# One transposing DMA for each set of queries or keys, a branch per engine at the end, and another order of the work on batch 1

## The edit

Each set is turned by one `dma_start_transpose` instead of one for each tile of 128 tokens; the tiles for it lie in one run of `12 * 32` columns per tile. Norms of later rounds are due three lots behind the set's update instead of six. Batch 1's squares move from ScalarE to GpSimd; its sum stands ahead of the statistics of rows 4 to 7, its guess ahead of their guess, and its refinement and split in lot 0. Some projections and tasks of the feed-forward part take other lots. TensorE turns own groups 0 and 1 ahead of lot 0. At the end every engine loads the flag and branches for itself, with a hint set at the place where it begins to wait for the flag; before, the flag was loaded behind the block and an `If` followed.

```diff
-PROJECT_AT = {2: 1, 3: 3, 4: 12, 5: 19, 6: 26, 7: 28}
-OWN_AT = {('r', 0): 4, ('x', 0): 31, ('lr', 0): 32, ('lg', 0): 34, ('lg', 1): 35, ('f', 0): 37, ('h', 0): 38, ('f', 1): 39, ('h', 1): 40, ('f', 2): 41, ('h', 2): 45, ('f', 3): 46, ('h', 3): 48, ('rs', 0): 49}
+PROJECT_AT = {2: 1, 3: 3, 4: 12, 5: 21, 6: 25, 7: 29}
+OWN_AT = {('r', 0): 7, ('x', 0): 32, ('lr', 0): 33, ('lg', 0): 34, ('lg', 1): 35, ('f', 0): 38, ('h', 0): 39, ('f', 1): 40, ('h', 1): 41, ('f', 2): 46, ('h', 2): 48, ('f', 3): 49, ('h', 3): 50, ('rs', 0): 51}
...
-NORMS_AT, NORMED = ordered(3, 6)
+NORMS_AT, NORMED = ordered(3, 3)
...
+        def learn(eng):
+            hints.append((eng, eng.mark_branch_hint_location()))
+            eng.wait_ge(decided, 1)
+            eng.reg_load(failed[eng.engine], flag[0:1, 0:1])
...
+        def split_slots(steps, v, b, values, keys):
+            ...
+            steps.done(eng.tensor_copy(high, values.unsqueeze(3).to_broadcast([P, QT, heads_of(b), 2, CD])))
+            steps.wait()
+            return eng.tensor_tensor(low, values, high[:, :, :, 0, :], ALU.subtract)
...
             def turn_queries(qi):
                 r, b = QUERIES[qi]
-                groups = GQ if b == 0 else GO
                 sp.wait_ge(q_split, qi + 1)
-                for q in range(QT):
-                    at = q * heads_of(b) * SLOT
-                    sp.dma_start_transpose(queries_of(r, b)[:, :, q * P:(q + 1) * P],
-                                           s_q[:, qi % QBUF, at:at + groups * P])\
-                      .then_inc(q_turned[qi % QBUF], 16)
+                sp.dma_start_transpose(later_queries(r, b), s_q[:, qi % QBUF, 0:QT * (GO if b else GQ) * P])\
+                  .then_inc(q_turned[qi % QBUF], 16)
             def turn_keys(b):
                 sp.wait_ge(k_split, b)
-                for q in range(QT):
-                    ...
+                sp.dma_start_transpose(k_oth[:, b - 1], s_k[:, (b - 1) % KBUF, :]).then_inc(k_turned[(b - 1) % KBUF], 16)
...
+            learn(sp)
             sp.wait_ge(y_stored, 16)
... (VectorE)
-            split_queries(2, 4)
             copy_own(1)
             evict_values(0)
             evict_values(1)
+            split_queries(2, 4)
+            variance((0, 1))
             row_stats(2)
...
-                steps.done(dve.scalar_tensor_tensor(flag[:, :], flags[:, 3:4], flags[:, 4:5], flags[:, 6:7], ALU.is_lt,
-                                                    ALU.max))
-                steps.wait()
+                dve.scalar_tensor_tensor(flag[:, :], flags[:, 3:4], flags[:, 4:5], flags[:, 6:7], ALU.is_lt,
+                                         ALU.max).then_inc(decided, 1)
...
                 if i == 0:
-                    variance((0, 1))
-                    refined_rows(2)
-                if i == 1:
-                    copy_own(3)
                     refine_norms((0, 1))
                     split_q((0, 1))
+                    copy_own(3)
+                    refined_rows(2)
... (GpSimd, square(b))
                 if b < FRONT_B:
-                    pool.wait_ge(first_squared, 1)
+                    pool.wait_ge(evicted, QT)
                 else:
                     pool.wait_ge(task_used, TASK["p", b] + 1)
-                    if b >= 3:
-                        pool.wait_ge(var_ready, SUMMED.index((0, b - 2)) + 1)
-                    both = qko[:, :, QT * (b - 1):QT * b, :]
-                    pool.tensor_tensor(sqo[:, (b - 1) % 2, :, :, :], both, both, ALU.mult).then_inc(squared, 1)
-                    pool.wait_ge(squared, SQUARED.index((0, b)))
+                if b >= 3:
+                    pool.wait_ge(var_ready, SUMMED.index((0, b - 2)) + 1)
+                both = qko[:, :, QT * (b - 1):QT * b, :]
+                pool.tensor_tensor(sqo[:, (b - 1) % 2, :, :, :], both, both, ALU.mult).then_inc(squared, 1)
+                pool.wait_ge(squared, SQUARED.index((0, b)) + 1)
... (ScalarE)
                 if i == 0:
                     copy_own(2)
-                    act.wait_ge(evicted, QT)
-                    act.activation(sqo[:, 0, :, :, :], qko[:, :, 0:QT, :], ACT.Square).then_inc(first_squared, 1)
+                    guess_norms((0, 1))
+                if i == 1:
                     guess_rows(2)
-                if i == 1:
-                    guess_norms((0, 1))
... (TensorE)
-                        last = mm(sc[:, at + j, k * T:(k + 1) * T], keys_of(b)[rows, h // 4, k * P:(k + 1) * P],
-                                  queries_of(r, b)[rows, h // 4, :])
+                        last = mm(sc[:, at + j, k * T:(k + 1) * T].rearrange("p (q t) -> p q t", q=QT),
+                                  keys_of(b)[rows, h // 4, k, :], queries_of(r, b)[rows, h // 4, :, :])
...
             turn_own(0)
+            turn_own(1)
             for i in range(LOTS_ALL):
                 if i < SETS:
                     scores(i)
-                if i < GQ - 1:
-                    turn_own(i + 1)
+                if i + 2 < GQ:
+                    turn_own(i + 2)
... (build; learn(eng) stands at the end of every engine's program)
-        premises_failed = nc.values_load(flag[0:1, 0:1])
-        with nc.If(premises_failed):
-            nc.clear_and_free_semaphores(sems)
-            ...
+        failed = nc.alloc_registers("failed")
+        sems, hints = straight(nc, flag, failed, x, x_t, fcols, consts, wts, late, m2, hit, out)
+        outer = nc.cur_bb.parent
+        for eng, hint in hints:
+            eng.br_eq(failed[eng.engine], 0, "done", "general").branch_hint(hint)
+        nc.switch_bb("general", parent=outer)
+        ...
+        nc.br("done")
+        nc.switch_bb("done", parent=outer)
```

More of the change, by code:

```diff
@@ L99 @@
 GQ, GO = H // 4, 3
+PH = 4 * GO
 Q_SCALE, K_SCALE = 1024.0, 256.0
@@ L1563, in _, with straight @@
                 by_token(i)
-def straight(nc, flag, x, x_t, fcols, consts, wts, late, m2, hit, out):
+def straight(nc, flag, failed, x, x_t, fcols, consts, wts, late, m2, hit, out):
     sems = []
@@ L1641, in straight @@
         s_q = sb("s_q", [P, QBUF, QT * H * SLOT], F16)
-        s_k = sb("s_k", [P, KBUF, (QT * OH + 2) * SLOT], F16)
+        s_k = sb("s_k", [P, KBUF, QT * PH * SLOT], F16)
         qk_own = sb("qk_own", [P, GQ, 2, T], F16)
-        q_later = sb("q_later", [P, ITERS - 1, GQ, T], F16)
-        q_oth = sb("q_oth", [P, 2 * (B - 1), GO, T], F16)
-        k_oth = sb("k_oth", [P, B - 1, GO, T], F16)
+        q_later = sb("q_later", [P, ITERS - 1, QT * GQ, P], F16)
+        q_oth = sb("q_oth", [P, 2 * (B - 1), QT * GO, P], F16)
+        k_oth = sb("k_oth", [P, B - 1, QT * GO, P], F16)
         e_sb = sb("e_sb", [P, LOTS, SETW, QT * T])
@@ L1684, in straight @@
                              "sk_set"))
-        first_squared, slots_set = sem("first_squared"), sem("slots_set")
+        slots_set = sem("slots_set")
         rows_ready, rows_guessed = sem("rows_ready"), sem("rows_guessed")
@@ L1697, in straight @@
             sem(n) for n in ("sc_full", "exp_done", "pv_done", "o_copied", "task_full", "task_used"))
-        sums_ready, xn_ready, gate_ready, ge_ready, gated, xg_ready, lr_ones = (
-            sem(n) for n in ("sums_ready", "xn_ready", "gate_ready", "ge_ready", "gated", "xg_ready", "lr_ones"))
+        decided, sums_ready, xn_ready, gate_ready, ge_ready, gated, xg_ready, lr_ones = (
+            sem(n) for n in ("decided", "sums_ready", "xn_ready", "gate_ready", "ge_ready", "gated", "xg_ready", "lr_ones"))
+        hints = []
+        def learn(eng):
+            hints.append((eng, eng.mark_branch_hint_location()))
+            eng.wait_ge(decided, 1)
+            eng.reg_load(failed[eng.engine], flag[0:1, 0:1])
         block = ctx.enter_context(nc.Block())
@@ L1729, in bank, with later_queries, keys_of, in_slots @@
             return pq[:, BANK_OF[task], :]
+        def later_queries(r, b):
+            return q_later[:, r - 1] if b == 0 else q_oth[:, r * (B - 1) + b - 1]
         def queries_of(r, b):
+            if r == 0 and b == 0:
+                return qk_own[:, :, 0, :].rearrange("p g (q t) -> p g q t", q=QT)
+            return later_queries(r, b).rearrange("p (q g) t -> p g q t", q=QT)
+        def keys_of(b):
             if b == 0:
[L1734 to L1738, removed]
+                return qk_own[:, :, 1, :].rearrange("p g (q t) -> p g q t", q=QT)
+            return k_oth[:, b - 1].rearrange("p (q g) t -> p g q t", q=QT)
+        def in_slots(v, b):
+            return v[:, 0:QT * (H if b == 0 else PH) * SLOT].rearrange("p (q h x) -> p q h x", q=QT, x=SLOT)\
+                [:, :, 0:heads_of(b), :]
+        def split_slots(steps, v, b, values, keys):
+            eng = steps.eng
+            v = in_slots(v, b)
+            values = values.rearrange("p (q h c) -> p q h c", q=QT, c=CD)
+            if keys:
+                high, low = v[:, :, :, 0:2 * CD].rearrange("p q h (a z) -> p q h a z", a=2), v[:, :, :, 2 * CD:3 * CD]
+            else:
```

(46 more changed lines are left out.)

## What the kernel has to compute

```python
# x: (8, 256, 128); 16 heads of 8; three rounds
xn = layernorm(x)
q, k, v = ln(xn, lna) @ Wq.T + bq, ln(xn, lnb) @ Wk.T, ln(xn, lnb) @ Wv.T + bv
for i in range(3):
    sq = ln(qcur @ lq.T + lqb, lnc) * rsqrt(temp)      # per head, over 8 features
    sk = ln(k @ lk.T + lkb, lnd)
    out = softmax(sq @ sk.T / sqrt(8)) @ (v @ lv.T + lvb)
    diff = mean(abs(out - prev))                       # over ALL batches
    converged = (diff < thr + fac * diff) and i > 0    # also sets the window for later rounds
    if not done and not converged: qcur, prev, temp = qcur + out, out, temp + 0.005
s = attn @ Wo.T + bo
g = silu(ffn(xn))       # blockwise: the argmax of (xn @ m1) @ m2 + mb picks w1's and w2's columns
return x + s * g
```

## Baseline

| | |
|---|---|
| median of 3 runs | 167.09 us (166.91 to 169.56) |
| the profiled execution | 166.73 us |
| its span, slowest core | 164.7 us (cores 162.0 to 164.7) |
| granted TensorE clock, mean of that core | 0.888 |
| busy: PE, PEld, DVE, ACT, POOL | 124.6, 62.4, 90.4, 103.2, 67.4 us |
| TensorE's largest waits for transposed sets | q_later 6.5, k_oth 3.6, q_oth 2.0 us |

### One profiled run, no edit

One profiled execution on the slowest core, in us unless ns is written; L12 is line 12 of the kernel. 1 busy time (PEld: TensorE's weight loads), 2 busy tenths in 40 slices (PEclk: granted clock), 3 DMA queues, 4 the chain that ended last, 5 costly groups with the idle time before them and its releaser, 6 DMA issues.

```text
span 164.7 us, 3665 instructions; the slowest of 8 cores (162.0 to 164.7 us)
## 1 busy us (share of the span) xinstructions
PE 124.6 (76%) x1374; PEld 62.4 (38%) x1374; DVE 90.4 (55%) x296; ACT 103.2 (63%) x125; POOL 67.4 (41%) x154
## 2 busy tenths in 40 slices
PE   7992586386998049988899687888999898969500
PEld 7981242242543024343444332334434643333300
DVE  6578859946127701277577947535456229522440
ACT  3353495447498414869998775665899399968000
POOL 7777566635134741455953895020323023300000
PEclk9998559957699855999999999999999999999975
DMA  4987101332310042111331124320110200110100
GB/s 121 230 260 238 43 6 22 74 60 40 72 26 4 18 94 48 24 28 24 74 75 25 28 58 98 75 52 0 26 28 0 48 4 4 24 26 6 32 0 20
DMA packets 23433, 8.78 MB, mean 53 GB/s; under 512 B 20141, under 2 KB 22957, under 8 KB 23406
## 3 DMA queue, kind: packets, MB, share of 16 engines
q1 hardware_dynamic: 23118, 8.29, 21.9%
q10 hardware_dynamic: 288, 0.16, 0.4%
HBM read 3.67 MB, written 0.13 MB: 23 GB/s over the span
## 4 chain that ended last, share of the span: by engine, by line
PE 26%; issue 18%; DVE 18%; POOL 15%; DMA 9%; ACT 5%; SPq 4%; POOLq 1%; DVEq 0%; ACTq 0%
PE f_pq L2458 19%; PE f_sc L2458 6%; SPq L1816 4%; ACT f_e_sb L2438 3%; DMA f_q_oth<-f_s_q 3%; POOL f_qn L2307 3%; POOL f_s_q L1762 3%; POOL f_s_q L1764 3%; DMA f_k_oth<-f_s_k 3%; DVE f_qko L1911 2%; DMA f_col_s<-in_fcols 2%; DVE f_vo L1913 2%; DMA f_q_later<-f_s_q 2%; DVE f_x_sb L2140 1%; DVE f_o_t L2008 1%
## 5 line engine op out<-in xcount | busy, mean ns | idle before, releaser
L2438 ACT ACTIVATE f_e_sb<-f_sc 128x1536 f32<-128x1536 f32 (+1 forms) x63 | 88.4, 1441 | 33.5 <-PE f_sc L2458 33.3
L2458 PE MATMUL f_pq<-f_e_sb,f_vo 128*18 128x256 f32 (+3 forms) x560 | 40.9, 403 | 0.4 <-ACT f_e_sb L2438 0.2
L2458 PE MATMUL f_sc<-f_q_oth,f_k_oth 32*128 32x256 f16 x280 | 21.4, 283 | 9.5 <-DMA f_q_later<-f_s_q 6.5
L2022 DVE RECIPROCAL f_rden<-f_pq 128x20 f32<-128x20 f32 (+1 forms) x20 | 5.5, 274 | 33.1 <-PE f_pq L2458 33.0
L2458 PEld LDWEIGHTS f_pq<-f_e_sb,f_vo 128*18 128x18 f32 (+3 forms) x560 | 13.3, 103 | 16.1 <-issue 9.9
L2458 PE MATMUL f_pq<-f_late_s,f_o_t 128*128 128x170 f32 (+3 forms) x80 | 16.6, 334 | 2.0 <-DVE f_o_t L2008 1.9
L2458 PEld LDWEIGHTS f_pq<-f_late_s,f_o_t 128*128 128x128 f32 x80 | 12.2, 209 | 11.5 <-issue 9.6
L2458 PEld LDWEIGHTS f_sc<-f_q_oth,f_k_oth 32*128 32x128 f16 x280 | 7.5, 94 | 23.8 <-issue 16.0
L2328 POOL TENSOR_TENSOR f_qko<-f_qko,f_reso 128x160 f32<-128x160 f32 x7 | 3.7, 525 | 28.1 <-DVE f_reso L2026 28.1
L2458 PE MATMUL f_pq<-f_e_sb,f_v 128*9 128x256 f32 (+2 forms) x192 | 14.1, 416 | 0.6 <-DVE f_res L2026 0.6
L2008 DVE COPY f_o_t<-f_pq 128x256 f32<-128x256 f32 x20 | 8.4, 421 | 8.0 <-PE f_pq L2458 7.9
(11 more groups left out here) (198 smaller groups left out, 183.5 us busy)
## 6 DMA issues: line engine op xcount, KB each, us to landing
f_late_s<-in_late SPq DMA_DIRECT2D x1, 1017.0 KB, 13.8
f_x_sb<-in_x SPq DMA_DIRECT2D x1, 512.0 KB, 11.1
f_xt<-in_x_t SPq DMA_DIRECT2D x1, 512.0 KB, 12.0
f_q_oth<-f_s_q SPq DMA_TRANSPOSE x28, 2.4
f_x_sb<-in_x SPq DMA_DIRECT2D x2, 128.0 KB, 4.1
f_x_sb<-in_x SPq DMA_DIRECT2D x1, 256.0 KB, 5.1
f_xt<-in_x_t SPq DMA_DIRECT2D x1, 256.0 KB, 5.3
f_k_oth<-f_s_k SPq DMA_TRANSPOSE x14, 2.4
```

What stands on the lines that cost most here:

```text
L2022: steps.done(dve.reciprocal(over, wide[:, :, :, w - 1]))
L2438: act.activation(e_sb[:, i % LOTS, 0:n, :], sc[:, bank:bank + n, :], ACT.Exp, scale=1.0 / (Q_SCALE * K_SCALE)).then_inc(exp_done, 1)
L2458: return pe.matmul(out_, l, r, start=start, stop=stop)
```

## Expected

The prediction took TensorE, busy over 90% from about 60 us, plus the tail behind the last flag as the bound. Its terms, 3.5 + 3.6 + 1 + 0.5 + 1.5 = 10.1 us, took 167.1 to 157.0 us, 8 in 10 between 153.0 and 162.0.

## Timing with the edit

The changed kernel takes 721.8 us (median of 10 runs) against 167.1 us before; the ratio is 4.32 (95% interval 4.31 to 4.34). I had predicted 157.0 us.

A forecast was written before the change was run, and what follows sets the result against it.

The forecast's parts named there:

- strongest way to the slow side: Double-sized transpose and pulled-forward norms make sets late: two new 3 us waits, slower front, about 171 us; over 2% slower 0.04.
- a transpose of twice the size at twice the cost: Slow-side part: the double-sized transpose costs twice as much to issue and land, so sets arrive no sooner.
- earlier norms hold up GpSimd: Slow-side part: norms pulled forward hold GpSimd ahead of batch 4's and 5's squares, whose sets then come late.
- TensorE is busy over 90% of the time from 60 us on: Claimed bound from about 60 us: the end moves with earlier delays, plus the tail behind the last flag.
- The wait for round 1's first queries: TensorE's 6.5 us wait for round 1, batch 0: earlier norms and one issue fewer win about 4, less 0.5 allowed.
- The front: First two batches' keys: earlier guess, refinement and split, two serial issues saved per key set; the 3.6 us wait goes.
- Clock and later query waits: Shorter wait gives about 1 us back from granted clock 0.50 at 57 to 60 us; later query waits, 0.5 us.
- The single transpose: Saves one issue of about 1.25 us at round 1's queries, landing near 2.5 us; 0.5 us allowed for later landing.
- The tail: Flag done at 159.13 us, span ends at 164.7; branch per engine with hint saves about 1.5 of 5.6 us.

## Review

### Why the prediction was wrong

**The main cause.** The changed kernel takes 721.8 us because it runs two programs: the fast one, and behind it for 557.8 us the general one. One moved number does it. The work on the attention heads runs in 63 lots, and a table says in which lot each other task stands. The task that fills the residual columns (`('r', 0)` in `OWN_AT`), by which a head's output is added to its queries, went from lot 4 to lot 7, but the own batch's first eight heads are turned through those columns in lot 5: in the trace of the changed kernel TensorE reads the matrix at 33.30 us and VectorE fills it at 37.35. Those heads' round-1 queries get no update, their output changes too little, and the test for convergence sets the flag that calls the general program. With that number alone put back the kernel took 163.84 us; the kernel before with that number alone changed took 726.5 us.

**How near the flag stood.** Worked out on the host in double precision from the inputs, as the fast program sums it (all own heads, ten of each other batch, over 262,144): the mean change of round 1 is 0.01122 to 0.01142 on the eight cores, and it counts as converged below threshold / (1 - factor) = 0.01 / 0.9 = 0.01111. Without the update of eight heads it is 0.00988 to 0.01036. All eight cores cross.

**The step that failed.** The prediction added up waits won from 167 us and so took for granted that the changed kernel computes what the one before does and ends at the flag; the measured kernel goes on for 557.8 us behind it. `('r', 0)` stands in the first lines of the diff, and no term and no rival asked who reads what it writes. Its strongest way to the slow side had two parts and ended at 171 us. One was a transpose of twice the size at twice the cost: it was issued in 1.2 us like a single one and landed 0.3 to 0.5 us later. The other was that earlier norms hold up GpSimd: with the norms six lots behind again the kernel took 178.0 us, 14 us more. Neither held.

One reading was wrong as well: that TensorE is busy over 90% of the time from 60 us on, so that the end moves with every delay before. It is 93% from 60 to 90 us, but 87% from 90 to 130 and 83% from 130 to 155, and a late gap did change the end (the feed-forward tasks below).

**The terms, with the flag clear.** The run with the number put back tests the rest of the sum: 163.8 us where I had 157, so 3.3 us were won and not 10.1. Each term, with what I had expected of it:

- The wait for round 1's first queries (6.5 us before, 3.5 us to be won): it became 2.6 us, so 3.9 us were won on the slowest cores. The reason holds: with the norms six lots behind again, the wait was 5.7 us.
- The front (3.6 us to be won from the waits for the first two key sets): mis-sized. Batch 1's wait went, batch 2's was 2.7 us on the slowest core (0.6 to 2.8 on the others that had one) where it had been 1.7, and on the median core lot 8, the first that needs batch 2, began 1.2 us earlier. Batch 2's norms were guessed at 28.9 us but refined from 31.4 on, since VectorE's order puts the eviction of batch 3 ahead and waited 2.15 us for TensorE to project it; earlier squares of batch 1 don't touch that. On the slowest core that key transpose also landed late, 5.2 us after its issue where 2.7 us is the median, for a reason that isn't shown.
- Clock and later query waits (1.5 us to be won): behind the wait for round 1's first queries the granted clock was 0.50 until 66 us in the kernel before, and until 60 us with the number put back. On the median core the lead over the kernel before grew from 4.7 us at lot 15 to 6.7 us at lot 50.
- The single transpose: I counted it inside the other terms, and too small. With two transposes a set again the kernel took 170.75 us, 6.9 us more, and TensorE's waits for transposed sets grew by 5.4 us (median of cores 0 to 3), most at the keys of the first batches.
- The tail (1.5 us to be won by a branch per engine with a hint): nothing. With the old end the kernel took 163.66 us against 163.84, and the flag's end lies 5.26 to 5.58 us before the span's end on its 8 cores against 5.33 to 5.60. The Trainium skill (Runtime: NRT & Kernel Launch, Instruction fetch mechanics) says that a taken branch to code outside the fetched window has to wait for a fetch. No run here shows such a stall.
- What the sum left out: the feed-forward tasks' lots. The last three of them (`f3`, `h3` and `rs`) moved into lots 49 to 51 beside a turn, from 46 to 49. The lead shrank there from 6.7 to 3.3 us; with the old lots the kernel took 160.2 us, 3.7 us less. That is about half of the gap between 163.8 and 157.

**What stays open.** Six lots instead of three for the norms cost 14 us, of which the traces show the first 3 at round 1's first queries and the rest in two late stretches at a granted clock of 0.72 and 0.64. The second of them begins with a wait of 3.5 us that the trace follows back to GpSimd: it stood 10.4 us at a feed-forward product ahead of the last set's norm, an order that the moved `rs` makes; no run took that alone back. Why the clock was 0.50 from 100 to 109 us in the first, with TensorE busy throughout, stays open. So does what the second transpose costs beyond the 5.4 us of waits.

### What to carry to other kernels

When a diff moves a task in a table of places, list first what the task writes and who reads it, and see that it stays ahead of the first reader: a wait on a counter of tasks keeps an order but doesn't know the right one, and a tile with zeros in it gives a number instead of a fault. When a kernel has a fallback, its flag is part of the forecast: ask how near the data stand to it, here 1% on the nearest core. In a profile, look at the count of instructions before the times; a jump from 1,374 to 5,518 matmuls tells of another program, not of a slower one.

### What the runs showed of the hardware that I had not expected

- A transposing DMA within SBUF costs nearly the same for one tile or two: the issue took 1.21 to 1.25 us either way (medians), and it landed 2.4 us after the issue for 384 columns, 2.5 for 512, 2.7 for 768 and 3.0 for 1,024. A few landed up to 5.2 us after it.
- Loading the flag and branching on each engine with a prefetch hint, instead of behind the block, moved the 5.5 us between the flag and the span's end by under 0.1 us. Where the flag was set, the first load of the general program followed 2.45 us after it with the new end and 2.13 us with the old one.
- What a lower granted clock costs: with six lots for the norms TensorE was busy for 17.25 of 18 us at 0.72 and finished 140 matmuls, against 208 in 16.42 us at 1.00 with three (not all the same ones). One stretch at 0.50 lay behind 1.8 us in which TensorE stood and ended 3 us later; the next, from 100 to 109 us, came while it was busy.
